# Four graph layers on eight cores: the end of layer 1 in pairs, work moved between engines, first tiles of layers 2 and 3 in halves

### What is the reference?

```python
h = relu(layernorm(x)); x = x + L0(h)   # softmax(leaky_0.2(typed scores)) @ val, projected
h = relu(layernorm(x)); x = x + L1(h)   # leaky_0.1(h @ B + mean of neighbours' h @ W)
h = relu(layernorm(x)); x = x + L2(h)   # below
h = relu(layernorm(x)); x = x + L3(h)   # softmax(leaky_0.2(h_i . A_k . h_j) where adj) @ h
# L2:
Wh = h @ W
e = leaky_relu(s_i[:, :, None] + s_j[:, None, :], 0.2)   # s_i = Wh @ a_src, s_j = Wh @ a_dst
e = where(adj == 0, -inf, e)
h_prime = softmax(e) @ Wh
```

### What was edited?

Layer 1's end works in pairs of rows, and the additions to x of rows 0 to 5 go to GpSimd. Group (4, 6) of layer 2 is normalized on VectorE with (x - mean) * rstd, so GpSimd makes no norm_bias for it. In layer 2, tile 1's z goes to GpSimd, the eviction of whv for rows 4 to 7 to VectorE, and tile 0's relu and maximum go in halves. In layer 3, tile 0's scores, relu and maximum go in halves, ahead of the scaled queries of the later groups. v's fold moves behind the first tile's scores of layer 0. The branch hints of ScalarE and VectorE are set earlier in the list.

```diff
-HINTED = ("turn", 2, 0, R)
+HINTED = ("degree", 0, 2)
...
+DIRECT = ((2, 4, 6),)
-ENDS_ON_ACT = ("val", "wh", "s_j")
+ENDS_ON_ACT = ("val", "s_j")
+ACT_WH = 4
...
+    if (layer, b, e) in DIRECT:
+        return [("norm", layer, b, e, "dve")]
...
+def ends_on_act(step):
+    return step[0] in ENDS_ON_ACT or step[0] == "wh" and step[2] < ACT_WH
...
-    order += [("fold", "v"), ("empty",) + d0, ("empty",) + q0[0], ("empty",) + d1]
-    order += [ev for st in q0[1:] for ev in both(*st)] + [("split", "v"), ("bias_x",)]
+    order += [("empty",) + d0, ("empty",) + q0[0], ("empty",) + d1] + [ev for st in q0[1:] for ev in both(*st)]
...
+    beside[(0, "C")] = [("fold", "v")] + beside.get((0, "C"), [])
+    beside.setdefault((0, "C"), []).extend([("split", "v"), ("bias_x",)])
...
-    order += [("degree", 0, 2), ("update", 0, 2), ("degree", 2, 4), ("update", 2, 4), ("leaky", 0, 4),
-              ("degree", 4, 6), ("mean", 4, 6), ("own", 4, 6), ("x_add", 0, 4)] + seen[4:]
+    order += [("degree", 0, 2), ("update", 0, 2), ("leaky", 0, 2), ("x_add", 0, 2, "pool")]
+    order += [("degree", 2, 4), ("update", 2, 4), ("leaky", 2, 4), ("x_add", 2, 4, "pool"), ("row_stats", 2, 0, 2)]
+    order += [("degree", 4, 6), ("mean", 4, 6), ("own", 4, 6)] + seen[4:]
     order += [("warm", 14, (1, 6, 8), OUT), ("stats", 2) + g0, ("rstd", 2) + g0]
-    order += [("degree", 6, 8), ("update", 6, 8)]
-    order += [("leaky", 4, 8), ("x_add", 4, 8), ("stats", 2) + g1, ("rstd", 2) + g1] + norm(2, *g0) + [("fill",) + t0]
+    order += [("degree", 6, 8), ("update", 6, 8), ("leaky", 4, 6), ("leaky", 6, 8), ("x_add", 4, 6, "pool")]
+    order += [("x_add", 6, 8, "dve"), ("stats", 2) + g1, ("rstd", 2) + g1] + norm(2, *g0) + [("fill",) + t0]
     on_act, on_dve = norm(2, *g2)
-    order += [("warm", 6, (2,) + g0, OUT), ("stats", 2) + g2, ("rstd", 2) + g2, ("empty",) + t0, on_dve]
-    order += norm(2, *g1) + [("fill",) + t1, on_act, ("fill",) + t2, ("fill",) + s0, ("empty",) + t1, ("empty",) + t2]
+    order += [("warm", 6, (2,) + g0, OUT)] + [("stats", 2) + g2, ("rstd", 2) + g2] + norm(2, *g1) + [on_dve, ("empty",) + t0, on_act]
+    order += [("fill",) + t1, ("fill",) + t2, ("fill",) + s0, ("empty",) + t1, ("empty",) + t2]
...
-    beside = {(0, "A"): [("fill",) + w2, ("fill",) + w3, ("empty",) + w1, ("empty",) + w2],
-              (1, "B"): [("empty",) + w3],
-              (0, "C"): [("warm", 8, (2,) + g2, OUT)], (1, "C"): [("warm", 4, (2,) + g2, OUT)],
+    beside = {(0, "A"): [("fill",) + w2, ("fill",) + w3, ("empty",) + w1],
+              (0, "C"): [("empty",) + w2, ("empty",) + w3],
+              (0, "D"): [("warm", 8, (2,) + g2, OUT)], (1, "C"): [("warm", 4, (2,) + g2, OUT)],
...
-    order += norm(3, *g2) + both(*t2) + [("empty", "scaled", 3) + g + (0,) for g in GROUPS[3][1:]]
+    scaled = [("empty", "scaled", 3) + g + (0,) for g in GROUPS[3][1:]]
+    halves = [("front0_half", 3, 0, 2 * R, hf) for hf in range(2)] if not all_types else []
+    relus = [("relu_half", 3, 0, 2 * R, hf) for hf in range(2)] if not all_types else []
+    order += norm(3, *g2) + both(*t2) + halves + relus + scaled
...
+                        elif ev[0] == "x_add" and ev[3] == "pool":
+                            _, b, e, _ = ev
+                            pool.wait_ge(pooled, e // 2)
+                            nc.gpsimd.tensor_tensor(xs[:, b:e, :], xs[:, b:e, :], upd[:, b:e, :], ALU.add
+                                                    ).then_inc(joined, 1)
...
-                        elif ev[0] == "front0" and ev[1] == 2 and ev[2] >= 2:
+                        elif ev[0] == "front0" and ev[1] == 2 and ev[2] >= 1:
                             _, _, t, g = ev
-                            if t == 2:
+                            if t == 1:
                                 wait_emptied(pool, rows_of("s_j", 2, 0, R))
                                 pool.wait_ge(minus_done, R)
-                                pool.wait_ge(z0_ready, len(Z0_PARTS) + 1)
...
+                            for hf in range(2) if t == 0 else ():
+                                nc.scalar.activation(scores[:, hf, :], s_j[:, hf * HALF:(hf + 1) * HALF], ACT.Relu,
+                                                     bias=whv[:, t, D:D + 1], scale=4.0).then_inc(relu2, 1)
...
+                        elif ev[0] == "relu_half":
+                            _, _, t, g, hf = ev
+                            act.wait_ge(dots_ready, hf + 1)
+                            act.wait_ge(probs_ready, g - Z + 1)
+                            nc.scalar.activation(z[:, g % Z, hf * HALF:(hf + 1) * HALF], scores[:, hf, :], ACT.Relu,
+                                                 scale=4.0).then_inc(relu3, 1)
```

More of the change, by code:

```diff
@@ L155, in order_of @@
     if not all_types:
+        loop.remove(("front1", 3, 0, 2 * R))
+        loop.remove(("front0", 3, 0, 2 * R))
+        loop.remove(("relu", 3, 0, 2 * R))
         last = ("front1", 3, R - 1, 3 * R - 1)
@@ L308, in one_pass @@
             hi_steps = [ev[1:] for ev in order if ev[0] == "empty" and ev[1] in HI_KINDS]
-            dve_steps = [ev[1:] for ev in order if ev[0] == "empty" and ev[1] not in ENDS_ON_ACT]
-            act_steps = [ev[1:] for ev in order if ev[0] == "empty" and ev[1] in ENDS_ON_ACT]
+            dve_steps = [ev[1:] for ev in order if ev[0] == "empty" and not ends_on_act(ev[1:])]
+            act_steps = [ev[1:] for ev in order if ev[0] == "empty" and ends_on_act(ev[1:])]
             masked_on_pool = [t for t in range(R) if t not in MASKED_ON_PE]
@@ L313, in one_pass @@
             degrees = [ev[1:] for ev in order if ev[0] == "degree"]
+            joins = [ev for ev in order if ev[0] == "x_add" and ev[3] == "pool"]
             rstds = [ev[1:] for ev in order if ev[0] == "rstd"]
@@ L345, in one_pass @@
             own_done = sem(tag + "own_done")
+            joined = sem(tag + "joined")
             picks_ready = sem(tag + "picks_ready")
@@ L490, in _ @@
                             ins = nc.gpsimd.tensor_tensor(rstd[:, b:e], var_eps[:, b:e], minus_half[:, b:e], ALU.pow)
-                            if ev[1:] in CENTRED:
+                            if ev[1:] in CENTRED + DIRECT:
                                 ins.then_inc(rstd_done, 1)
@@ L495, in _ @@
                             pool.wait_ge(stats_done, 2 * k + 2)
-                            pool.wait_ge(rstd_step, len([st for st in rstds[:k + 1] if st not in CENTRED]))
+                            pool.wait_ge(rstd_step, len([st for st in rstds[:k + 1] if st not in CENTRED + DIRECT]))
                             nc.gpsimd.tensor_tensor(norm_bias[:, b:e], minus_mean[:, b:e], rstd[:, b:e], ALU.mult
@@ L555, in _ @@
                             _, _, t, g = ev
-                            pool.wait_ge(relu3, t + 1)
+                            pool.wait_ge(relu3, t + 1 + (not all_types))
                             nc.gpsimd.tensor_tensor(z[:, g % Z, :], z[:, g % Z, :], minus[:, t, :], ALU.add
@@ L629, in _ @@
                             if SCORES <= bank_of(st) < OUT and layer == 2:
-                                pe.wait_ge(pooled, 1 + (bank_of(st) - SCORES) // 2)
+                                pe.wait_ge(pooled, 1 + bank_of(st) - SCORES)
                             if bank_of(st) in (TURNED, TURNED + 1) and layer in (1, 3):
@@ L745, in _ @@
                                     mm.then_inc(picks_ready, 1)
+                        elif ev[0] == "front0_half":
+                            hf = ev[4]
+                            ks = slice(hf * HALF, (hf + 1) * HALF)
+                            bank = scores[:, hf, :]
+                            if hf == 0:
+                                pe.wait_ge(bias_ready, 2 * R)
+                                pe.wait_ge(minus_done, R)
+                                for half in range(2):
+                                    nc.tensor.matmul(scores[:, half, :], ident_bf[:, :],
+                                                     minus[:, 0, half * HALF:(half + 1) * HALF], start=True, stop=False)
+                                wait_emptied(pe, [s for s in dve_steps if scales_queries(s) and s[2] == 0])
+                            wait_hi(pe, rows_of("turn_h", 3, 4 * hf, 4 * hf + 4))
+                            nc.tensor.matmul(bank, src_hi[:, 0, 0:P], hT_hi[:, ks], start=False, stop=False)
+                            nc.tensor.matmul(bank, src_lo[:, 0, 0:P], hT_hi[:, ks], start=False, stop=False)
+                            wait_emptied(pe, rows_of("turn_h", 3, 4 * hf, 4 * hf + 4))
+                            nc.tensor.matmul(bank, src_hi[:, 0, 0:P], hT_lo[:, ks], start=False, stop=True
+                                             ).then_inc(dots_ready, 1)
                         elif ev[0] == "front0" and ev[1] == 3:
@@ L895, in _ @@
                                     ins.then_inc(mean_done, 1)
-                        elif ev[0] == "empty" and ev[1] in HI_KINDS + ENDS_ON_ACT:
```

(89 more changed lines are left out.)

### What did one profiled run look like?

The page is one execution under the profiler, slowest core; times in us unless marked ns, Lnnn a source line. Parts: engine busy times, 40 slices in busy tenths (PEclk is TensorE's granted clock), DMA queues, the critical chain, the costliest instruction groups (busy, mean ns, idle before and its releaser), DMA issues. The chain is left out here.

```text
span 151.5 us, 3495 instructions; the slowest of 8 cores (150.1 to 151.5 us)
## 1 busy us (share of the span) xinstructions
PE 133.9 (88%) x1259; PEld 109.6 (72%) x1259; DVE 118.2 (78%) x350; ACT 112.3 (74%) x212; POOL 61.4 (41%) x76
## 2 busy tenths in 40 slices
PE   5979798999979989799969769999999779999690
PEld 5956374668647679499958669999994458787690
DVE  0959888998898997929985996899766679888860
ACT  3166669788785778798779999995676897887820
POOL 1695804996000014510440299900538075652000
PEclk9999999999999999999999978999999999999998
DMA  4889980000000000000000000000000000002011
GB/s 131 192 146 162 151 136 6 0 6 0 0 0 0 4 0 4 2 0 4 2 0 4 0 0 0 2 0 6 0 0 4 0 0 0 4 0 69 0 45 37
DMA packets 3747, 4.25 MB, mean 28 GB/s; under 512 B 272, under 2 KB 2448, under 8 KB 3728
## 3 DMA queue, kind: packets, MB, share of 16 engines
q0 software_dynamic: 1152, 2.10, 9.2%
q1 hardware_dynamic: 2576, 1.90, 4.8%
HBM read 5.57 MB, written 0.52 MB: 40 GB/s over the span
## 5 line engine op out<-in xcount | busy, mean ns | idle before, releaser
L790 PE MATMUL turned<-ident,probs 128*128 128x128 f32 x192 | 26.1, 280 | 4.2 <-ACT probs L977 3.0
L977 ACT ACTIVATE probs<-z,exp_bias 128x1024 f32<-128x1024 f32 x24 | 27.6, 1150 | 1.3 <-DVE exp_bias L1014 1.2
L790 PEld LDWEIGHTS turned<-ident,probs 128*128 128x128 f32 x192 | 21.8, 143 | 7.0 <-ACT probs L977 6.0
L490 POOL TENSOR_TENSOR rstd<-var_eps,minus_half 128x2 f32<-128x2 f32 (+1 forms) x11 | 9.3, 847 | 37.7 <-DVE minus_mean L1070 37.6
L1258 DVE TENSOR_TENSOR pT<-turned,pT 128x512 f16<-128x512 f32 x32 | 20.5, 683 | 3.9 <-ACT pT L993 3.8
L993 ACT ACTIVATE pT<-turned 128x512 f16<-128x512 f32 x32 | 17.4, 597 | 3.9 <-PE turned L790 3.9
L441 PE MATMUL out_ps<-val_hi,pT 128*128 128x128 f16 x112 | 19.5, 219 | 0.5 <-DVE xs L1272 0.5
L443 PE MATMUL out_ps<-val_hi,pT 128*128 128x128 f16 x112 | 19.5, 219 | 0.0
L442 PE MATMUL out_ps<-val_lo,pT 128*128 128x128 f16 x112 | 19.5, 219 | 0.0
L551 POOL TENSOR_TENSOR z<-s_j,minus 128x1024 f32<-128x1024 f32 x6 | 12.6, 2140 | 7.5 <-DVE z L1207 7.5
L942 ACT ACTIVATE probs<-scores 128x512 f32<-128x512 f32 x16 | 9.6, 598 | 8.0 <-DVE scores L1178 7.9
(11 more groups left out here) (247 smaller groups left out, 333.5 us busy)
## 6 DMA issues: line engine op xcount, KB each, us to landing
code<-in_adj POOLq DMA_DIRECT2D x8, 256.0 KB, 8.4
xs<-in_x SPq DMA_DIRECT2D x2, 256.0 KB, 3.3
w_later<-in_later SPq DMA_DIRECT2D x1, 384.0 KB, 7.2
w_early<-in_early SPq DMA_DIRECT2D x1, 256.0 KB, 5.4
out_x<-xs SPq DMA_DIRECT2D x1, 256.0 KB, 2.3
w_early<-in_early SPq DMA_DIRECT2D x1, 195.5 KB, 6.5
out_x<-xs SPq DMA_DIRECT2D x1, 128.0 KB, 3.6
out_x<-xs SPq DMA_DIRECT2D x2, 64.0 KB, 1.8
```

The costliest lines, as they stand in the source:

```text
L790: mm = nc.tensor.transpose(turned[:, hf, j * P:(j + 1) * P], probs[:, g % 2, c * P:(c + 1) * P], ident[:, :])
L977: nc.scalar.activation(probs[:, g % 2, :], z[:, g % Z, :], ACT.Exp, bias=exp_bias[:, g % 2:g % 2 + 1], accum_out=row_sum[:, g % 4:g % 4 + ...
```

### What were the times without the change?

| What | Value |
|---|---|
| time before, median of 3 runs | 153.83 us (153.72 to 153.89) |
| the profiled execution's own time | 153.26 us |
| its span on the slowest core (core 5) | 151.5 us; cores 150.1 to 151.5 us |
| PE busy | 133.9 us, 88% |
| DVE busy | 118.2 us, 78% |
| ACT busy | 112.3 us, 74% |
| POOL busy | 61.4 us, 41% |
| granted TensorE clock, core 5, 88.50 to 93.05 us | 0.58, then 0.65; 1.00 on the other cores |

### Did it help?

The kernel now needs 1.8% less time.

The changed kernel takes 151.20 us (median) against 153.86 us for the kernel before beside it: the ratio is 0.9823, with a 95% interval of 0.9801 to 0.9844, a gain of 2.65 us where 0.85 us was forecast. One of the four executions of each kernel was in a slower state (166.81 and 168.20 us), which the ratio leaves out. The profiled execution took 151.01 us. Its page begins so; part 1 has an engine's busy us, share of the span and instructions.

The account below looks back on a forecast made before the run. On the slowest core, one serial chain from layer 1's pooling to layer 2's second exponential was taken as the limit, then TensorE for the rest of layer 2; 0.25 + 0.55 + 0.05 = 0.85 us gave 153.0 us, range 152.3 to 153.8.

Parts of the forecast that it names:

- The forecast of 0.25 us for layer 1's end: Layer 1's end: second group's statistics hardly earlier; skipping one group's norm_bias and normalizing it on VectorE brings s_j some 0.25 us.
- The 0.55 us for the start of layer 2: Layer 2, up to the second exponential: whv evictions off ScalarE, halves for tile 0, tile 1's z from GpSimd gain 0.55 us.
- Layer 3 gains nothing: Layer 3's start: 0 gain, as a sooner maximum of tile 0 waits in ScalarE's order behind tile 1's relu.
- moving v's fold off its start: Layer 0's start: about 0.05 us; TensorE starts sooner, but ScalarE and VectorE do the same work beside tile 1's queries.

### Why was the prediction wrong?

**The main cause of the miss that the runs show is VectorE's last branch. The step that failed is where the prediction's sum stops: at the last addition to x, with what follows put at nothing.** With that branch VectorE jumps over a second pass that is not used here. In the kernel before it needed 2.7 to 3.4 us to its next instruction on every core, and on seven of the eight cores VectorE was the last engine to arrive; after the change it needs 0.63 us. With ten idle memsets at the start of VectorE's stream as the only edit, the kernel before shows the same 0.63 us and gains 0.75 us (0.2 to 1.3). With VectorE's branch hint as the only thing taken away, the changed kernel shows 2.8 to 3.6 us; with layer 3's halves taken away instead, the branch lies at the same record of the stream, 452, and takes 0.63 us. So it is shown that more instructions ahead of the branch and the hint together shorten it. In the time, the run without the hint (ratio 0.9887, 0.9816 to 0.9959) cannot be told from the changed kernel (0.9823, 0.9801 to 0.9844).

The median time from the last addition to a core's end fell from 4.21 to 2.78 us in the profiled executions, which is more than the branch is worth. Where the branch is short, the landing of the last store ends the core, and that varies from core to core: the five kernels with the short branch have medians of 2.78 to 3.57 us, the changed kernel the lowest, and the three with the long one 3.94 to 4.21 us.

How stream and hint work together is inferred from the DMA records, which do not name the engine that fetches. In every kernel one fetch starts when VectorE is 316 to 320 records into its stream, and in those whose branch lies at record 452 or 453 another starts at 437 to 444. The kernel before has its branch at record 443 and shows no such fetch ahead of it; at 452 or 453 the fetch has started, and with a hint it seems to bring the target. The Trainium skill states, in "Runtime: NRT & Kernel Launch", section "Instruction fetch mechanics", that a taken branch whose target is not in the current window of two pages forces a DMA fetch of the target page before execution can go on. The trace agrees: where the fetch starts only behind the branch, the next instruction comes 2.7 to 3.4 us after it. The same section of the Trainium skill gives refills of 16 KiB. On queue 14 the records show 8,192 bytes each, and 16,384 only on queue 8, so for queue 14 the measurement decides.

**That the hints moved is not the reason.** The prediction left them out of the sum, and rightly: with the new places alone the kernel before took 153.87 us (ratio 0.9993, 0.9974 to 1.0011).

**The forecast of 0.25 us for layer 1's end was right: 0.24 us.** The second group's statistics came hardly earlier, as forecast: from the first to the last degree it took 5.11 us instead of 5.35, but from there to the statistics 3.49 instead of 3.28. Behind them s_j came 0.21 us sooner, with one group normalized on VectorE and no norm_bias made for it.

**The 0.55 us for the start of layer 2 (two evictions off ScalarE, tile 0 in halves, tile 1's z on GpSimd) were nearly right.** From the first s_j to the second exponential 0.39 us went, and 0.11 us more show between the last exponential of layer 2 and the first of layer 3, which layer 3's halves do not explain: they stay when the halves are taken back. That TensorE's chain gained more than ScalarE's exponentials show is a reading, not a test.

**"Layer 3 gains nothing" was a second step that failed, by 0.18 us.** The prediction said that an earlier maximum of tile 0 waits in ScalarE's queue. So it does; but the same maximum frees tile 0's banks of scores for tile 2. Before, TensorE stood idle for 0.76 us until that maximum; after the change it computes tile 2's scores without that wait. They were then ready when ScalarE ended the exponential, and the gap ahead of the relu of tile 2 closed. Without the halves the 0.18 us were gone on every core.

**Layer 0 gained 0.16 us between its first and second exponential, where moving v's fold off its start was put at 0.05 us.** The fold was not moved back by itself, so which engine gave this is open. What it gave ahead of the first exponential is not read: there the cores of one execution differ by more than that.

**The sum.** The stages up to the last addition gave 1.1 us where 0.85 was forecast, and the shorter branch 0.75 us when added to the kernel before. That is 1.85 of 2.65 us. The rest goes with TensorE's clock and is luck as far as the runs show. In the profiled execution before, core 5 was granted 0.50, the lower of its two levels (1.2 and 2.4 GHz), from 88.8 to 92.2 us; it lost 1.4 us there and was the slowest core. TensorE had been busy for 1.09 of the 3.0 us before, but so it had on core 2, which kept the higher level. The two cores' stretches, core 5 first: window, its us, busy us of TensorE, weight load, VectorE, ScalarE and GpSimd, granted clock:

```profile
85.50:88.50 3.00, 1.09 (x8) 0.86 (x8) 2.65 (x7) 3.00 (x7) 2.52 (x2) 1.00 0.00 0
88.80:92.20 3.40, 3.40 (x18) 3.40 (x17) 2.89 (x8) 3.40 (x6) 3.40 (x2) 0.50 0.00 0
...
85.50:88.50 3.00, 1.09 (x8) 0.86 (x8) 2.65 (x7) 3.00 (x7) 2.44 (x2) 1.00 0.00 0
88.80:92.20 3.40, 3.40 (x32) 3.30 (x31) 3.33 (x10) 3.40 (x6) 3.40 (x2) 1.00 0.00 0
```

In all profiled executions a core's mean clock is 0.989 or less where it had such a stretch, and 0.993 or more elsewhere. By this mark the slowest core had one in 21 of the 23 executions of the kernel before from which the experiments' ratios are taken, but in only one of the three behind the changed kernel's own ratio, and there level with another core. Without it the gain is smaller. The two executions of the kernel before in which no core had one took 153.14 and 153.15 us, and the one of the changed kernel 151.01: 2.1 us. With such cores left out everywhere, the slowest of the rest took 150.9 to 151.0 us (median of the spans) before and 149.2 after: 1.7 us. So by this estimate 0.5 to 1.0 of the 2.65 us is luck, and the 1.85 us of stages and branch lie between 1.7 and 2.1. The change does not remove the lower clock. With its hints at the old place, the same stages and the same short branch, the changed kernel had it on 7 of 32 cores (eight in each of four executions) and took 151.54 us (ratio 0.9871, 0.9828 to 0.9915); 54 of 184 cores had it in the kernel before, 2 of 24 in the changed one. Whether the change makes it rarer is open, and no run held the clock fixed.

### What carries over to other kernels?

Read the trace to the very end of each core, and with it the branches, drains and waits for stores that count as no work: the last engine to arrive sets the time, here with 3 us in which hardly anything was busy. A branch hint is worth only what the code fetch makes of it, so measure the time from the branch to the next instruction, and be suspicious of any change of a few instructions that moves the time by about a microsecond: ten memsets on an idle engine are a cheap test. When tile t's result comes sooner, ask not only who waits for it but also which buffer its reader frees for tile t+2. When the slowest core sets the time, compare also the cores that kept the clock: a few executions can differ by luck as much as by the change.

### What did the runs show of the hardware?

- From VectorE's taken branch to its next instruction it took 0.63 us in the five kernels with a fetch and a hint ahead of it, and 2.5 to 3.6 us in the three that lacked one of them, on eight cores each.
- The last store landed 1.9 to 4.3 us after the last addition began, differently from core to core of one execution; with the branch short it is what ends a core.
- The 128x256 addition on VectorE took 0.83 us beside one on GpSimd of 0.84 us, while 128x512 on VectorE alone took 0.69 us and 128x256 on GpSimd alone 0.73 us. The Trainium skill, "SBUF — State Buffer", section "Summary: rules for kernel authors", states that where VectorE has two SBUF inputs while GpSimd's operation reads SBUF, the second to issue blocks until the first ends. The trace fits: GpSimd ran from 74.42 to 75.26 us, and VectorE, begun at 74.70, ended at 75.53 us. So half the addition saved VectorE no time: of the 0.21 us that layer 1's end lost between the last degree and the statistics, 0.14 us is this addition and 0.07 us leaky in pairs (0.76 instead of 0.69 us). No run has the smaller addition on VectorE alone.
